# A relational graph network: products in lumps, block counts built earlier, and the last blocks summed later

**Profile.** How to read it: one execution, slowest core, us unless ns; L and a number is a source line. 1 busy time by engine, 2 the same in 40 slices (tenths; PEclk the granted TensorE clock), 3 DMA queues, 4 the chain that set the end, 5 groups by cost and what they waited for, 6 DMA issues and landing times.

```text
span 5604.7 us, 93329 instructions
## 1 busy us (share of the span) xinstructions
PE 4754.2 (85%) x15886; PEld 2896.5 (52%) x15887; DVE 2158.0 (39%) x4917; ACT 506.4 (9%) x1506; POOL 3928.3 (70%) x4072
## 2 busy tenths in 40 slices
PE   7999888888898899778999999888778988876665
PEld 4555545444555555445555555555445555554443
DVE  5111255556555555422233334344322222333333
ACT  2222200000000000000000000000000111111111
POOL 1654477777777777477777766777677777777776
PEclk9999988999999999999999999999998999997778
DMA  5555434555555656556866775555566766654443
GB/s 186 175 167 168 143 107 146 169 168 184 174 195 183 198 187 195 180 174 184 237 203 206 222 222 155 155 165 170 159 193 180 210 182 185 202 159 117 121 121 105
DMA packets 619567, 974.28 MB, mean 174 GB/s; under 512 B 198081, under 2 KB 443469, under 8 KB 619469
## 3 DMA queue, kind: packets, MB, share of 16 engines
q0 software_dynamic: 195072, 532.94, 32.9%
q10 hardware_dynamic: 410612, 428.87, 23.1%
q1 hardware_dynamic: 13785, 11.32, 0.7%
HBM read 728.76 MB, written 244.03 MB: 174 GB/s over the span
## 4 chain that ended last, share of the span: by engine, by line
PE 39%; POOL 31%; issue 16%; DMA 5%; DVE 3%; DVEq 2%; ACTq 2%; ACT 1%; POOLq 1%; SPq 0%
POOL gath L507 31%; PE bank L1238 17%; PE bank L1172 11%; PE bank L1333 6%; DMA gath<-ytab,rowslot 3%; PE bank L1165 2%; PE bank L1304 1%; DMA gath<-in_x,rowslot 1%; PE bank L1352 1%; ACTq L357 1%; DVE hot L911 1%; DVE ystage L995 1%; DVEq L357 1%; DVEq L388 0%; PE bank L1151 0%
## 5 line engine op out<-in xcount | busy, mean ns | idle before, releaser
L507 POOL DMA_INDIRECT gath<-ytab,rowslot x3744 | 3616.6, 966 | 1284.9 <-issue 1103.7
L1238 PE MATMUL bank<-gath,hot 128*128 x9328 | 2521.8, 418 | 603.0 <-SPq L485 452.8
L1238 PEld LDWEIGHTS bank<-gath,hot 128*128 128x128 f32 x9328 | 1822.9, 205 | 1232.5 <-issue 994.6
L911 DVE SCALAR_TENSOR_TENSOR hot<-node_no,base,dst_t 128x256 f32<-128x256 f32 x2142 | 1018.6, 485 | 1871.9 <-PE bank L1238 1836.7
L1172 PE MATMUL bank<-w_sb,h_t 128*128 128x512 f32 x2352 | 1037.5, 594 | 0.0
L1333 PE MATMUL bank<-dense 128*128 128x512 f32 x1568 | 714.2, 608 | 47.0 <-DMA dense<-htab 30.6
L1172 PEld LDWEIGHTS bank<-w_sb,h_t 128*128 128x128 f32 x2352 | 449.4, 191 | 503.1 <-issue 489.0
L507 POOL DMA_INDIRECT gath<-in_x,rowslot x320 | 308.8, 965 | 367.5 <-ACT rowslot L576 279.6
L595 ACT COPY rowslot<-rows_t x936 | 180.8, 193 | 4086.1 <-PE bank L1238 3516.4
L1333 PEld LDWEIGHTS bank<-dense 128*128 128x128 f32 x1568 | 304.5, 196 | 398.2 <-issue 362.2
L973 DVE TENSOR_TENSOR s_sb<-bank,rin 128x256 f32<-128x256 f32 x147 | 62.4, 424 | 667.3 <-issue 324.9
(11 more groups left out here) (198 smaller groups left out, 860.1 us busy)
## 6 DMA issues: line engine op xcount, KB each, us to landing
ytab<-ystage ACTq DMA_DIRECT2D x294, 512.0 KB
gath<-ytab,rowslot POOLq DMA_INDIRECT x3744, 2.8
dense<-atab ACTq DMA_DIRECT2D x56, 1024.0 KB
atab<-dense ACTq DMA_DIRECT2D x64, 784.0 KB
dense<-atab ACTq DMA_DIRECT2D x56, 768.0 KB
dense<-htab ACTq DMA_DIRECT2D x56, 512.0 KB
dense<-htab ACTq DMA_DIRECT2D x56, 384.0 KB
rtab<-rstage ACTq DMA_DIRECT2D x147, 128.0 KB
```

The source lines that it names most:

```text
L507: pool.indirect_dma_start(out=gath[:, i, :], out_offset=None, in_=table, in_offset=bass.IndirectOffsetOnAxis(ap=rowslot[:, i:i + 1], axis= ...
L911: V.scalar_tensor_tensor(hot[:, 2 * j:2 * j + 2, :], node_no[:, :].unsqueeze(1).broadcast_to([P, 2, P]), base[:, ds(row, 1)], given[:, col ...
L1238: made = mm(acc[:, 0:D], lhsT=hot[:, i, :], rhs=gath_flat[:, ds(of[i], D)], start=False, stop=False)
```

**Timings so far.**

| | before |
|---|---|
| time, median of 3 (lowest to highest) | 5610.37 us (5600.31 to 5613.36) |
| the profiled execution: time / span | 5606.81 us / 5604.7 us |
| TensorE busy | 4754.2 us (85%) |
| GpSimd busy | 3928.3 us (70%) |
| VectorE busy | 2158.0 us (39%) |
| ScalarE busy | 506.4 us (9%) |
| mean granted TensorE clock | 0.937 |
| the chain that ended last | TensorE 39%, GpSimd 31%, issue 16%, DMA 5% |

**Reference program.**

```python
# x (6250, 256) f32; 200000 edges sorted by dst, dst = 6250 * u**2, so low nodes have most edges; 8 relations; 3 layers
def _rgcn_layer(x, W, root, bias, src, dst, seg):      # seg = edge_type * N_NODES + dst
    agg = jax.ops.segment_sum(x[src], seg, num_segments=N_REL * N_NODES)
    agg = agg.reshape(N_REL, N_NODES, -1)
    return jnp.einsum('rnd,rde->ne', agg, W) + x @ root + bias

h = x
for l in range(2):
    h = relu(_rgcn_layer(h, weights[l], roots[l], biases[l], src, dst, seg))
h = sigmoid(_rgcn_layer(h, weights[2], roots[2], biases[2], src, dst, seg))
return layernorm(x + h)
```

**Patch.**

- Count stages per item of layer 0: from 2 (17 items) and 1 (30 items) to 3 (6 items), 2 (12 items), 1 (22 items) and none (7 items). Six, four and two units an item. Six stage buffers are held in place of four. For room they share memory with the last layer's weights, which are loaded after layer 0's gathers.
- x stage: the products come in lumps of two beside one stretch of quads, rather than one by one; ten tiles' products in place of eight are made ahead of the stage.
- Layers 1 and 2: four items without a block stand ahead of the seven items with the last group's blocks.
- The least number of quads of the first items rises; in layer 0, as already in the others, the item behind the dense tiles names the rows of four quads ahead of its other work; the two parts of VectorE's and ScalarE's loops are cut accordingly.

```diff
-STAGES_HELD = 4
+STAGES_HELD = 6
+STAGES_OF = 6 * (3,) + 12 * (2,) + 22 * (1,)
-SHARES = ((2, 2, 2, 1), (2, 2, 2, 1)) + 2 * (7 * (1,),)
+SHARES = ((2, 2, 2, 1), (2, 2, 2, 1), 7 * (1,), 4 * (0,) + 7 * (1,))
-XPARTS = (8, 4, 4) + 12 * (2,) + (1,)
+XHOSTS = ((2, 2, 2, 2), (2, 2), (2, 1)) + 11 * ((2,),) + 2 * ((1,),)
+XPARTS = tuple(len(hosts) for hosts in XHOSTS)
-    EARLY = 10
+    EARLY = 12
-    FIRST_X = T - sum(XPARTS)
+    FIRST_X = T - sum(sum(hosts) for hosts in XHOSTS)
...
+    def stage_run(n):
+        return STAGES_OF[n], sum(STAGES_OF[:n]) - STAGES_OF[n] * n
...
+                made.append(("build", stage_run(n), s, s + here))
...
-                made.append(("dense", (g, b, many), s, s + n))
+                made.append(("dense", (g, b, many), s, s + n) if many else ("plain", None, s, s + n))
...
-        return l > 0 and isinstance(s, int) and s > 0 and TILE[l][s - 1] < KT
+        return isinstance(s, int) and s > 0 and TILE[l][s - 1] < KT <= TILE[l][s]
...
+        stage = shared[:, 0:STAGES_HELD * T * SEGS].rearrange("p (w t s) -> p w t s", t=T, s=SEGS)
+        last_w = shared[:, 0:KD * RD].rearrange("p (k n) -> p k n", n=RD)
+        def w_of(l, k, a, b):
+            return w_sb[:, l, k, a:b] if l < L - 1 else last_w[:, k, a:b]
+        def held(eng, t, of, k):
+            apart = max(of[0], 2)
+            at = (t - KT) % 2 * apart + k if isinstance(t, int) else eng.snap(((t - KT) & 1) * apart + k)
+            return stage[:, ds(at, 1), :, :]
+        def first_stage(t, of):
+            return of[0] * (t - KT) + of[1]
... SyncE:
+            after_first = sp.snap(x_total + total)
+            tell_arrived(0, after_first)
+            sp.wait_ge(flushed, 16 * STAGES_OF.count(3) * 3)
+            load_weights(L - 1, last_in)
+            tell_arrived(after_first, sp.snap(x_total + total * L))
... ScalarE, x stage:
-                    y_take(n, n % 2)
-                    n += 1
+                    for _ in range(XHOSTS[w][i]):
+                        if n + 1 < T:
+                            h_t_copy(n + 1, (n + 1) % 2)
+                        ...
+                        y_take(n, n % 2)
+                        n += 1
... ScalarE, items with two blocks:
-                        after = [after[0], lambda: load_block(l, g[0], blocks[1], 0), None,
+                        after = [after[0], lambda: load_block(l, g[0], blocks[1], 0),
                                  lambda: load_block(l, g[0], blocks[1], 1)]
... VectorE:
-            link(V.tensor_scalar(v["some"][:, :], part_no[:, :], float(KT + TWICE), 5.0, ALU.is_lt, ALU.mult))
+            link(V.tensor_scalar(v["some"][:, :], part_no[:, :], float(KT + FRONT), 9.0, ALU.is_lt, ALU.mult))
... TensorE:
             products(7, 1, 0)
+            x_tile(9, 1)
+            products(8, 0, 0)
+            x_tile(10, 0)
+            products(9, 1, 0)
             pe.wait_ge(plan_in, 48)
...
                 for i in range(XPARTS[w]):
-                    if n + 1 < T:
-                        x_tile(n + 1, (n + 1) % 2)
-                    products(n, n % 2, 0)
-                    n += 1
+                    for _ in range(XHOSTS[w][i]):
+                        if n + 1 < T:
+                            x_tile(n + 1, (n + 1) % 2)
+                        products(n, n % 2, 0)
+                        n += 1
...
+                if l == L - 2 and isinstance(s, int) and s == 2:
+                    pe.wait_ge(last_in, 16 * KD)
```

More of the change, by code:

```diff
@@ L95, in relational_graph_layers @@
     FAR_T = BLOCK - NEAR
-    MANY = max(0, UNITS // BATCH - (T - KT))
-    BUILT = KT + UNITS // BATCH - MANY
+    BUILDS = len(STAGES_OF)
+    FRONT = max(STAGES_OF.count(3), sum(len(share) for share in SHARES if 2 in share))
     ROW_X = T + 1
     PLANS = T + 1 + XWINDOWS + 1
-    FIRST_X = T - sum(XPARTS)
-    TWICE = sum(len(share) for share in SHARES if 2 in share)
+    FIRST_X = T - sum(sum(hosts) for hosts in XHOSTS)
+    def stage_run(n):
+        return STAGES_OF[n], sum(STAGES_OF[:n]) - STAGES_OF[n] * n
     def runs(l):
@@ L108, in runs @@
         if l == 0:
[L109 to L112, removed]
+            made += [("tile", j, j, j + 1) for j in range(KT)]
+            n, s = 0, KT
+            for many, items in itertools.groupby(STAGES_OF):
+                here = len(list(items))
+                made.append(("build", stage_run(n), s, s + here))
+                n, s = n + here, s + here
+            made.append(("plain", None, s, T))
             return made
@@ L123, in runs @@
                 s += 1
-        if s < T:
-            made.append(("plain", None, s, T))
+        made.append(("plain", None, s, T))
         return made
@@ L140, in after_tile @@
     def after_tile(l, s):
-        return l > 0 and isinstance(s, int) and s > 0 and TILE[l][s - 1] < KT
-    AFTER = sorted({TILE[l][s] for l in range(1, L) for s in range(T) if after_tile(l, s)})
+        return isinstance(s, int) and s > 0 and TILE[l][s - 1] < KT <= TILE[l][s]
+    AFTER = sorted({TILE[l][s] for l in range(L) for s in range(T) if after_tile(l, s)})
     def looped(l, s0, s1):
@@ L166, in relational_graph_layers @@
         yrow = [y.rearrange("n (r e) -> (n r) e", e=D) for y in ytab]
-        w_sb = sb("w_sb", [P, L, KD, RD])
+        w_sb = sb("w_sb", [P, L - 1, KD, RD])
         root_sb = sb("root_sb", [P, L, KD, D])
@@ L207, in relational_graph_layers @@
         agg = sb("agg", [P, KT, KD, R, P])
-        dense = sb("dense", [P, max(STAGES_HELD * T * SEGS, BLOCK * (GROUP * R + D))])
-        stage = dense[:, 0:STAGES_HELD * T * SEGS].rearrange("p (w t s) -> p w t s", t=T, s=SEGS)
+        shared = sb("shared", [P, KD * RD + max(STAGES_HELD * T * SEGS - KD * RD, BLOCK * (GROUP * R + D))])
+        stage = shared[:, 0:STAGES_HELD * T * SEGS].rearrange("p (w t s) -> p w t s", t=T, s=SEGS)
+        last_w = shared[:, 0:KD * RD].rearrange("p (k n) -> p k n", n=RD)
+        dense = shared[:, KD * RD:]
         at, blk_a, blk_h = 0, [], []
@@ L225, in relational_graph_layers @@
         o_sb = sb("o_sb", [P, D])
-        late = w_sb[:, 1:L, :, :].rearrange("p l k n -> p (l k n)")
+        late = w_sb[:, 1, :, :].rearrange("p k n -> p (k n)")
         rows_f = late[:, 0:CP]
         dst_f = late[:, CP:2 * CP]
-        dst_v = late[:, 2 * CP:3 * CP]
+        dst_v = shared[:, 0:CP]
         spread_hi = dst_v
@@ L233, in relational_graph_layers @@
         reach = dst_f
-        spread = late[:, 3 * CP:4 * CP]
+        spread = shared[:, CP:2 * CP]
         chunk_no = gath_flat[:, 0:CP]
@@ L286, in relational_graph_layers @@
         late_in = sem("late_in")
+        last_in = sem("last_in")
         dve_step = sem("dve_step")
@@ L383, in cut @@
                 return end
-            return eng.snap(((first * (parts - i) + end * i) >> parts.bit_length()) << 1)
+            whole = 1 << (parts - 1).bit_length()
+            share = round(whole * i / parts)
+            return eng.snap(((first * (whole - share) + end * share) >> whole.bit_length()) << 1)
         def unit(eng, u):
@@ L415, in closes @@
             return kind == "dense" and of[1] + of[2] * (s1 - s0) == BLOCKS
-        def stages_before(s):
-            n = min(s, BUILT) - KT
-            return max(0, 2 * n if n <= MANY else n + MANY)
+        def first_stage(t, of):
+            return of[0] * (t - KT) + of[1]
         def walk(eng, l, item, done=None):
@@ L459, in load_x @@
                 sp.dma_start(xin[:, i, :], x[ds((t + i) * P, P), :]).then_inc(x_in[i], 16)
-            with sp.Fori(2, EARLY, 2) as t:
+            with sp.Fori(2, EARLY - 2, 2) as t:
                 for i in range(2):
@@ L469, in _ @@
             sp.dma_start(bplan[0:1, :].rearrange("a (u k) -> a u k", k=BPLAN), bplan_c[0:UNITS, :]).then_inc(plan_in, 16)
+            load_x(EARLY - 2, 0)
+            load_x(EARLY - 2, 1)
             load_x(EARLY, 0)
@@ L472, in _, with load_weights, tell_arrived @@
                 sp.dma_start(root_sb[:, l, :, :], roots[l].rearrange("(k p) e -> p k e", p=P)).then_inc(late_in, 16)
-            for l in range(1, L):
+            def load_weights(l, loaded):
                 for k in range(KD):
-                    sp.dma_start(w_sb[:, l, k, :].rearrange("p (r e) -> p r e", e=D),
-                                 weights[l, :, k * P:(k + 1) * P, :].rearrange("r k e -> k r e")).then_inc(late_in, 16)
+                    sp.dma_start(w_of(l, k, 0, RD).rearrange("p (r e) -> p r e", e=D),
+                                 weights[l, :, k * P:(k + 1) * P, :].rearrange("r k e -> k r e")).then_inc(loaded, 16)
+            for l in range(1, L - 1):
+                load_weights(l, late_in)
             sp.wait_ge(plan_in, 48)
             x_total, _, total, _ = totals(sp)
[L480 to L485, removed]
+            def tell_arrived(first, end):
+                with sp.Fori(first, end, PAIRS) as s:
+                    landed = sp.snap(s * (16 // PAIRS) + 16)
+                    for i in range(SLOTS):
```

(72 more changed lines are left out.)

**Predicted.** GpSimd's gathers and TensorE were taken to set the pace in turns. The sum was 5610 - 27 - 14 + 4 - 14 = 5559 us, 8 times in 10 between 5524 and 5596 us.

**Effect.** Run time went up by 2.7%.

| | before | after |
|---|---|---|
| time, median of 4 | 5609.56 us | 5760.18 us (5754.72 to 5764.93) |
| ratio, 95% interval | | 1.0271 [1.0259, 1.0284] |
| profiled span | 5604.7 us | 5752.9 us |
| TensorE, GpSimd, VectorE busy | 4754.2, 3928.3, 2158.0 us | 4830.1, 4021.5, 2184.6 us |
| mean granted TensorE clock | 0.937 | 0.93 |

The account below looks back on a forecast made before the run.

Parts of the forecast that it names:

- GpSimd's rate sets the pace, one gather in 1.27 us: Whole kernel: GpSimd's full rate is one gather every 1.27 us; where it holds that, work moved to TensorE is free.
- Layer 1, four plain items give back 27 us: Layer 1, 3100 to 3420 us: four items without a block let TensorE catch up, taking back 27 of 29 us lost.
- a store of 40 us: Layer 1, before the last seven blocks: TensorE catches up by up to 32 slots, 40 us of gathers.
- Layer 2, nothing: Layer 2: no products, and gathers run in seven tenths of full rate to the end, so the same move gives nothing.
- End of layer 0, 14 us: Layer 0's end: seven plain items return 4 us of gathers and leave TensorE less behind, some 10 us more: 14 us.
- The 4 us inside the layer: Layer 0, 2150 to 2250 us: 76 of 79 gathers start; seven plain items bring those 4 us back.
- Front of layer 0, 4 us slower: Layer 0's first 100 us: quads named ahead help a little, the first item's six units add 10 us; 4 us slower taken.
- The way named as the strongest to the other side: Six-unit items bound by TensorE and VectorE, each 12 us over its gathers, 72 us, about 5628 us; slower overall had 0.08.
- x stage, 14 us less: x stage: two more products ahead fill a 6.2 us wait and pairs give gathers more lead, 14 us less.
- The forecast that gathers get more lead: x stage: products in pairs give the gathers more lead, part of the 14 us less; TensorE waited 29.4 us for gathers.

**Why the prediction was wrong.**

The main cause of the measured outcome: the kernel gathers 3840 times in place of 3744, 32 more in each of three layers, on the engine that paces them at 1.255 us each, which is 121 us. The added ones also land late and lengthen the layers' ends. It comes from one window. The four added items put tile 28, not tile 24, behind a dense tile, where a window is given at least seven quads (of four gathers each), and the edges of tile 28 span six. That makes 314 quads of 312, and the rounding to 32 slots makes 1280 gathers of 1248. With the least length set back by one quad and all else of the change kept, the kernel took 5610.7 us, and with tile 28's longer window alone added to the kernel before, it took 5751.6 us.

Point by point:

- **GpSimd's rate sets the pace, one gather in 1.27 us.** Right; the traces have 1.255 us. But the sum took the *number* of gathers as given. The diff touches it in two places (the least lengths, and which tiles follow a dense one), and neither was counted. This is the step that failed: 121 us, and some 30 us with the layers' ends, were in no term of the sum.
- **Layer 1, four plain items give back 27 us.** Wrong in sign. With the four items alone taken out of the changed kernel it took 5596.3 us, where with them and the same 1248 gathers it took 5610.7: they cost 14.4 us. The prediction counted the slots as a store of 40 us to be filled, and took back 27 us of a stall that only moved: gathers 641 to 768 of the layer stalled for 14.3 us before and 1.6 us after, gathers 769 to 896 for 19.6 and then 35.2 us. TensorE idled in the plain items (72% busy from 3220 to 3270 us). That they even cost time is explained by argument alone: the blocks then fell on narrower windows, in which the gathers are 15 us shorter and TensorE's work only 5 us.
- **Layer 2, nothing.** Its stalls were 18.2 us before and 16.4 after, so that is right but for the added gathers. The reason given, that its gathers run at seven tenths of the full rate, misreads the page: the digit 7 is GpSimd's busy share, and some 76% busy is its full rate. There was nearly nothing to win because the rate was already full.
- **End of layer 0, 14 us.** Right in sign, and a little more: with 1248 gathers the gap between the layers went from 48.7 to 30.2 us, which is 18.5 us. With only two plain items in place of seven it was 37.9 us, so it goes with the plain items. The 4 us inside the layer did not come on balance: the stalls of its last 128 gathers fell from 11.6 to 2.6 us, but others rose, and without the first 320 gathers they sum to 27.9 us in both.
- **Front of layer 0, 4 us slower.** The direction was right (more units an item stall the gathers), the term far too small: the stalls of the first 320 gathers rose from 25.7 to 61.7 us. With four units an item at most they were 24.3 us, and the kernel took 5585.9 us against 5610.7. The prediction priced the first item's extra matmuls only (10 us), though six items carry six units. The way named as the strongest to the other side was this one, with 72 us; it is real, and gives 38.6 us of stalls, 24.7 us of time. It was not what decided. How that stall divides between VectorE's hand-over of the units' one-hots and a lower granted clock (0.81 against 0.84) was not separated. (Its time of 5628 us is a slip: 72 us against 51 won make 5631 us.)
- **x stage, 14 us less.** Right in sign and more than hoped: layer 0's gathers start 22.6 us earlier. TensorE's waits for arrivals from 96 to 690 us fell from 29.4 to 9.2 us, and those ahead of transposes from 17.9 to 15.7 us, the longest from 6.2 to 1.2 us. Together these are 22.4 us. The forecast that gathers get more lead gave 20 of them and was priced too low; no run has this part of the change alone.

Without the added gathers the change is level with the kernel before: 22 us won ahead of layer 0 and 18.5 us at its end, against 37 us of stalls at the front of layer 0 and 9 us more of them in layer 1 (60.1 against 51.4 us).

**What to carry to other kernels.**

Before costing how work is rearranged, count the work of the pacing engine after the change. Minimum lengths and rounding to whole turns make it jump: here the count stood at exactly 39 turns of 32, and two quads more cost eight. Moving work into an engine's idle time helps only where the slack is at that moment. Slack placed ahead of a heavy stretch was idled away here, and the stretch then seems to have stalled shorter partners more. And where a wait goes away at one place and comes back in the same size at the next (33.9 us in gathers 641 to 896 before, 36.8 after, now all in their second half), the load was moved and not lifted.

**What the runs showed of the hardware.**

The padding gathers, which read one row 128 times, land far later than those that read spread rows. Gathers of the kernel after (their number, and the median us to landing of those whose landing the trace has, about one in 32), first 5600 to 5680 us, with ordinary rows:

```profile
gath<-ytab,rowslot POOLq DMA_INDIRECT x64, 3.0
```

and then 5686 to 5724 us, nearly all of them padding (and the GpSimd queue's packets, MB and share of the DMA engines):

```profile
q0 software_dynamic: 1125, 3.10, 80.8%
...
gath<-ytab,rowslot POOLq DMA_INDIRECT x27, 8.8
```

The kernel before, without padding, has this in its last 36 us of gathers, 5546 to 5582 us:

```profile
gath<-ytab,rowslot POOLq DMA_INDIRECT x28, 3.0
```

So it is not the end of the layer as such. The size is the same, 128 rows of 1 KB; 3.0 us become 8.8, and the DMA engines are 81% taken while they move 89 GB/s. The 8.8 us is a single landing, but it does not stand alone: the end of layer 0 has one of 10.6 us, and the kernel before with tile 28's longer window two, of 7.9 and 9.8 us. The gathers still *start* every 1.255 us, but they arrive more slowly, and TensorE takes a quad of four only every 6.7 us, as its timeline shows (SPq L514 is SyncE's word that gathers have landed):

```profile
5699.13 3.67 PE L1274 MATMUL bank<-gath,hot 128*128 x8 [3.18 <-SPq L514]
5705.81 3.58 PE L1274 MATMUL bank<-gath,hot 128*128 x8 [3.01 <-SPq L514]
5712.45 3.40 PE L1274 MATMUL bank<-gath,hot 128*128 x8 [3.06 <-SPq L514]
```

Four gathers at 1.255 us are 5.0 us; six quads at 1.7 us more are the 10 us that the end of the kernel grew by. That it is the repeated row is argued from the row numbers (all zero there), and no run gathered padding from spread rows. The Trainium skill, "DMA: Bandwidth & Descriptors", section "Anatomy of one DMA — SWDGE (gpsimd) path", puts a DMA at about 2.0 us plus its bytes over 436 GB/s. For 128 KB that is an estimate of 2.3 us by that page, a little below the 2.8 to 3.0 us of the ordinary gathers here and far below the 8.8 us of the padding, which has the same bytes. There the measurement decides.
